# Attention block with soft mixture of experts on 8 cores: three output buffers, transposes two groups ahead, longer cast rows

**Profile.** How to read it: one execution, slowest core, us unless ns; L and a number is a source line. 1 busy time by engine, 2 the same in 40 slices (tenths; PEclk the granted TensorE clock), 3 DMA queues, 4 the chain that set the end, 5 groups by cost and what they waited for, 6 DMA issues and landing times.

```text
span 2264.9 us, 31967 instructions; the slowest of 8 cores (2246.9 to 2264.9 us)
## 1 busy us (share of the span) xinstructions
PE 2013.0 (89%) x10974; PEld 977.2 (43%) x11171; DVE 1053.0 (46%) x1678; ACT 695.3 (31%) x1090; POOL 519.8 (23%) x487
## 2 busy tenths in 40 slices
PE   1598899999999999999999999999999999988464
PEld 0244444444444444444444444444444444444321
DVE  0116446372827254462718263453728172644346
ACT  1121414233141514132241414142331415051246
POOL 4411303022221213031222212030222212131331
PEclk9799999999999999999999999999999999999587
DMA  9945776756566666756565527364452626365376
GB/s 185 178 117 137 199 136 156 165 121 182 125 184 114 188 130 187 149 151 149 123 187 127 177 75 205 93 173 130 118 185 68 193 75 195 80 195 217 114 227 257
DMA packets 92125, 349.14 MB, mean 154 GB/s; under 512 B 8480, under 2 KB 38320, under 8 KB 68032
## 3 DMA queue, kind: packets, MB, share of 16 engines
q1 hardware_dynamic: 57696, 258.70, 34.9%
q0 software_dynamic: 34272, 88.38, 24.6%
HBM read 313.79 MB, written 65.01 MB: 167 GB/s over the span
## 4 chain that ended last, share of the span: by engine, by line
PE 68%; DVE 12%; POOL 6%; issue 6%; ACT 4%; DMA 1%; another core or an unknown queue 1%; SPq 1%; DVEq 0%; ACTq 0%; POOLq 0%
PE ps L604 21%; PE ps L626 10%; PE ps L647 10%; PE ps L674 9%; PE ps L717 4%; DVE bnb L1085 3%; PE ps L663 3%; DVE o_t L1116 3%; POOL rst L366 3%; DVE bnb L1086 3%; PE ps L732 2%; PE ps L689 2%; DVE o_t L1101 2%; POOL accs L406 2%; POOL rst L368 2%
## 5 line engine op out<-in xcount | busy, mean ns | idle before, releaser
L604 PE MATMUL ps<-x_fm,wring 128*128 128x512 bf16 x3010 | 674.8, 382 | 51.3 <-DVE o_t L1101 25.2
L604 PEld LDWEIGHTS ps<-x_fm,wring 128*128 128x128 bf16 x3072 | 300.1, 98 | 420.9 <-issue 66.6
L873 ACT ACTIVATE hA<-ps,colsS 128x512 bf16<-128x512 f32 x256 | 175.9, 687 | 858.2 <-PE ps L604 858.2
L1046 DVE TENSOR_TENSOR v_tm<-ps,b2vS 128x512 bf16<-128x512 f32 x128 | 88.5, 692 | 369.9 <-PE ps L647 369.9
L366 POOL TENSOR_SCALAR rst<-mv 128x1 f32<-128x1 f32 x64 | 83.7, 1307 | 697.0 <-DVE mv L1088 697.0
L626 PE MATMUL ps<-hA,wring 128*128 128x512 bf16 x1007 | 226.8, 381 | 9.4 <-ACT e_t L904 8.3
L689 PE MATMUL ps<-Sbf,hA 128*128 128x512 bf16 x930 | 225.3, 379 | 1.6
L647 PE MATMUL ps<-wring,hB 128*128 128x512 bf16 x1008 | 222.8, 379 | 0.8
L674 PE MATMUL ps<-v_tm,hB 128*128 128x512 bf16 x945 | 208.9, 379 | 0.8
L1071 DVE TENSOR_TENSOR S<-ps,S 128x512 f32<-128x512 f32 x224 | 155.0, 692 | 41.9 <-PE ps L674 41.9
L626 PEld LDWEIGHTS ps<-hA,wring 128*128 128x128 bf16 x1024 | 98.1, 98 | 130.7 <-issue 18.0
(11 more groups left out here) (161 smaller groups left out, 2054.5 us busy)
## 6 DMA issues: line engine op xcount, KB each, us to landing
wring<-wd SPq DMA_DIRECT2D x150, 1024.0 KB, 7.2
x_tm<-x SPq DMA_DIRECT2D x64, 512.0 KB, 10.9
Sbf<-S POOLq DMA_DIRECT2D x15, 2048.0 KB, 13.8
x_fm<-xT POOLq DMA_DIRECT2D x16, 1024.0 KB, 27.7
zdram<-z_t SPq DMA_DIRECT2D x64, 256.0 KB, 3.9
OUT<-wring SPq DMA_DIRECT2D x32, 512.0 KB, 4.3
wd<-wring SPq DMA_DIRECT2D x10, 1024.0 KB, 10.2
w1eb<-w1e POOLq DMA_DIRECT2D x16, 512.0 KB, 29.2
```

Of the source, the lines that this page charges most:

```text
L604: mm = t.matmul(p, w[:, kc, (m % 4) * 128:(m % 4 + 1) * 128], src_x[:, kc, :], start=(kc == 0), stop=(kc == NCH - 1))
L873: sc.activation(out=dst[:, m, :], in_=bank(where[(kind, b, m)]), func=AF.Gelu, bias=bias[:, m:m + 1]).then_inc(done, 1)
L1046: v.tensor_tensor(out=v_tm[:, ti, sl], in0=bank(where[("v", b, m)]), in1=b2v[:, sl], op=ALU.add).then_inc(v_v, 1)
```

**Old kernel.**

| What | Value |
|---|---|
| time, median of 3 | 2259.91 us (2258.54 to 2261.26) |
| the profiled execution's own time | 2266.48 us |
| its span on the slowest core (core 4) | 2264.9 us |
| spans of the eight cores | 2246.9 to 2264.9 us |
| mean granted TensorE clock | 0.956 on core 4, 0.961 to 0.963 on the others |
| TensorE busy | 2013.0 us, 89% |
| VectorE, ScalarE, GpSimd busy | 1053.0, 695.3, 519.8 us |
| 950 to 1080 us, inside the blocks | TensorE busy 124.55 of 130 us, granted clock 0.99 |
| 90 to 160 us, the product M | TensorE busy 49.18 of 70 us, granted clock 0.78 |
| 2200 to 2265 us, the last sums | TensorE 31.54, VectorE 42.83, ScalarE 43.71 of 65 us |

**Reference program.**

```python
def mlp(x, W1, b1, W2, b2): return gelu(x @ W1 + b1) @ W2 + b2

# x: (4, 8192, 1024) float32
q, k, v = (mlp(x, W1, b1, W2, b2) for each of q, k, v)          # 1024 -> 1024 -> 1024
scores = tril(einsum('bid,bjd->bij', q, k) / sqrt(1024 * 2048)) # no softmax: linear attention
out = layernorm(einsum('bij,bjd->bid', scores, v)) * ln_w + ln_b
x = layernorm(x + out)

xn = layernorm(x) * ln_gamma + ln_beta                          # soft mixture of experts
logits = einsum('bnd,des->bnes', l2norm(xn) * scale, l2norm(mu, axis=0))  # 16 experts x 16 slots
dispatch = softmax(logits over tokens' experts); combine = softmax(logits over all slots)
slot_in = einsum('bnd,bnes->besd', xn, dispatch)
slot_out = gelu(slot_in @ w1 + b1) @ w2 + b2                    # per expert, hidden 256
x = layernorm(x + einsum('besd,bnes->bnd', slot_out, combine))
```

**Patch.**

- `o_t` has three buffers instead of two. VectorE evicts the two halves of tile ti+1 (`o_out`) right behind the first norm of tile ti, ahead of `second_norm(ti-1)` and `residual(ti)`.
- The second norm of a block's fourth tile comes after one of the four accumulations `acc_add`, not after all four.
- z's transposes come after six of the eight value groups; the other two stand between transposes and logits. ScalarE copies them out (`z_out`) in the corresponding place.
- The last sums have eight buffers `w_f` instead of four, and the outputs lie elsewhere (`Sbf`).
- x, the weights and mu are laid out in HBM so that a partition's part is one row (16 KB of a weight half, instead of 2 KB rows). The casts go in another order, K0 ahead of x; the norm's and bias rows and the first x tiles are loaded after W2k and W2q have landed.
- The root for mu's norm is taken on ScalarE (Ln, Exp) instead of GpSimd (pow).
- To find room, the squares write over their input or into `hA`, and `b2e` lies in `mu_a`, loaded after the last block.

```diff
-    o_t = sb("o_t", [128, 2, C], F32)
+    o_t = sb("o_t", [128, 3, C], F32)
-    sq_junk = sb("sq_junk", [128, C], BF16)
...
-    w_f = [ring16[:, i * 2048:(i + 1) * 2048].bitcast(F32) for i in range(4)]
-    out_f = [ring16[:, (4 + i) * 2048:(5 + i) * 2048].bitcast(F32) for i in range(4)]
+    w_f = [ring16[:, i * 2048:(i + 1) * 2048].bitcast(F32) for i in range(8)]
+    out_f = [sbf16[:, i * 2048:(i + 1) * 2048].bitcast(F32) for i in range(4)]
...  GpSimd, the casts
-            g.dma_start(out=half(n), in_=src.rearrange("(k p) n -> p k n", p=128)[:, :, c0:c0 + 512]).then_inc(d_wc[n % 4], 16)
+            g.dma_start(out=wring[:, n % 4, :], in_=src).then_inc(d_wc[n % 4], 16)
...
-            g.dma_start(out=x_fm[:, :, :], in_=xT_in.rearrange("(k p) n -> p k n", p=128)[:, :, b * BLK:(b + 1) * BLK]).then_inc(d_x, 16)
+            g.dma_start(out=x_fm[:, :, :], in_=xT_in[b].rearrange("p (k n) -> p k n", n=BLK)).then_inc(d_x, 16)
...
+        cast_half(K0, w1k_in[0])
         load_x(0)
-        cast_half(K0, w1k_in, 0)
...
-        for h in range(2):
-            g.dma_start(out=w2kT[:, :, h * 512:(h + 1) * 512], ...
+        g.dma_start(out=S16[:, 0:NCH * C], in_=w2kT_in).then_inc(d_t, 16)
+        g.dma_start(out=S16[:, NCH * C:2 * NCH * C], in_=w2qT_in).then_inc(d_t, 16)
...
-        g.tensor_tensor(out=mrow, in0=mrow, in1=cm05[:, :].broadcast_to([128, ES]), op=ALU.pow).then_inc(p_mu, 1)
...  SyncE
-        for ti in range(NT):
-            load_tm(0, ti)
         for n in (K0, K1, V0, V1):
             wait_half(s, n)
             store_w(n)
+        s.wait_ge(d_t, 32)
+        for dst, srcc in ((b2v, b2v_in), (lnw, lnw_in), (lnb, lnb_in)):
+            s.dma_start(out=dst[:, :], in_=srcc).then_inc(d_ln, 16)
+        for ti in range(NT):
+            load_tm(0, ti)
...  TensorE, each block
-                hv_groups(b)
+                hv_groups(b, 0, 6)
                 z_transposes(b - 1)
+                hv_groups(b, 6, 8)
                 logit_groups(b - 1)
...  ScalarE
+        load_table(SET_LNEXP)
+        sc.wait_ge(d_c, 16 * 10)
+        sc.activation(out=musq, in_=muf, func=AF.Square).then_inc(a_mu, 1)
+        sc.wait_ge(v_mu, 1)
+        sc.activation(out=mrow, in_=mrow, func=AF.Ln).then_inc(a_mu, 1)
+        sc.wait_ge(a_mu, 2)
+        sc.activation(out=mrow, in_=mrow, func=AF.Exp, scale=-0.5).then_inc(a_mu, 1)
...
-            gelu("hv", b, 4, 8, hv, b1v, pe_hv, a_hv)
+            gelu("hv", b, 4, 6, hv, b1v, pe_hv, a_hv)
+            if b > 0:
+                z_out(b - 1)
+            gelu("hv", b, 6, 8, hv, b1v, pe_hv, a_hv)
...  VectorE, each block
+            o_out(b, 0)
             for ti in range(NT):
                 first_norm(b, ti)
+                if ti + 1 < NT:
+                    o_out(b, ti + 1)
                 if ti > 0:
                     second_norm(b, ti - 1)
-                    own()
                 residual(b, ti)
             if b < last:
-                for jt in range(NT):
+                acc_add(b, 0)
+            second_norm(b, 3)
+            if b < last:
+                for jt in range(1, NT):
                     acc_add(b, jt)
-            second_norm(b, 3)
...  VectorE, the last sums
-            i = tile % 4
+            i = tile % 8
             v.wait_ge(d_zi[b % 4], 32 * (b // 4 + 1))
-            if tile >= 4:
+            if tile >= 8:
                 if i % 2 == 0:
-                    v.wait_ge(a_fo, tile // 2 - 1)
+                    v.wait_ge(a_fo, tile // 2 - 3)
```

More of the change, by code:

```diff
@@ L48, in build_nc @@
     x_in = din("x", [t_tok, C])
[L49 to L55, removed]
+    xT_in = din("xT", [nblk, 128, NCH * BLK])
+    w1k_in = din("w1k", [2, 128, NCH * 512])
+    w1v_in = din("w1v", [2, 128, NCH * 512])
+    w1q_in = din("w1q", [2, 128, NCH * 512])
+    w2v_in = din("w2v", [2, 128, NCH * 512])
+    w2kT_in = din("w2kT", [128, NCH * C])
+    w2qT_in = din("w2qT", [128, NCH * C])
     cols_in = din("cols", [128, 9 * NCH])
@@ L61, in build_nc @@
     ffnscale = din("ffnscale", [128, 1])
-    mu_in = din("mu", [C, ES])
+    mu_in = din("mu", [128, NCH * ES])
     w1e_in = din("w1e", [NE, C, HE])
@@ L141, in build_nc @@
     b1e = sb("b1eS", [128, 2 * NE], F32)
-    b2e = sb("b2eS", [NE, C], BF16)
     scl = sb("sclS", [128, 1], F32)
@@ L171, in build_nc @@
     ceps = sb("ceps", [128, ntile], F32)
-    fin = sb("fin", [128, 4, 8], F32)
-    muf = o_t[:, :, :].rearrange("p a b -> p (a b)").rearrange("p (k e) -> p k e", e=ES)
+    fin = sb("fin", [128, 8, 8], F32)
+    muf16 = o_t[:, 0:2, :].rearrange("p a b -> p (a b)")
+    muf = muf16.rearrange("p (k e) -> p k e", e=ES)
     musq = z_t[:, 0:2, :].rearrange("p a b -> p (a b)").rearrange("p (k e) -> p k e", e=ES)
@@ L207, in build_nc @@
     so = b2v[:, :].bitcast(BF16).rearrange("p (a b) -> p a b", b=C)
+    b2e = mu_a[0:NE, :, :].rearrange("p a b -> p (a b)")[:, 0:C]
     def bdiag(ec, hc):
@@ L217, in build_nc @@
     eT = [zg_t[:, i, 0:ES] for i in range(2)] + [zg_t[:, i, ES:2 * ES] for i in range(2)]
-    w_f = [ring16[:, i * 2048:(i + 1) * 2048].bitcast(F32) for i in range(4)]
-    out_f = [ring16[:, (4 + i) * 2048:(5 + i) * 2048].bitcast(F32) for i in range(4)]
+    w_f = [ring16[:, i * 2048:(i + 1) * 2048].bitcast(F32) for i in range(8)]
+    out_f = [sbf16[:, i * 2048:(i + 1) * 2048].bitcast(F32) for i in range(4)]
     d_c = sem("d_c")
+    d_ln = sem("d_ln")
     d_gb = sem("d_gb")
@@ L239, in build_nc @@
     p_c = sem("p_c")
-    p_mu = sem("p_mu")
     p_xb = sem("p_xb")
@@ L346, in own, with cast_half @@
             g.wait_ge(p_seq, n_seq[0])
-        def cast_half(n, src, c0):
-            g.dma_start(out=half(n), in_=src.rearrange("(k p) n -> p k n", p=128)[:, :, c0:c0 + 512]).then_inc(d_wc[n % 4], 16)
+        def cast_half(n, src):
+            g.dma_start(out=wring[:, n % 4, :], in_=src).then_inc(d_wc[n % 4], 16)
         def load_x(b):
-            g.dma_start(out=x_fm[:, :, :], in_=xT_in.rearrange("(k p) n -> p k n", p=128)[:, :, b * BLK:(b + 1) * BLK]).then_inc(d_x, 16)
+            g.dma_start(out=x_fm[:, :, :], in_=xT_in[b].rearrange("p (k n) -> p k n", n=BLK)).then_inc(d_x, 16)
         def cast_expert(e):
@@ L365, in rstd1 @@
             g.wait_ge(v_mv1, tile + 1)
-            seq(g.tensor_scalar(out=rst[:, par:par + 1], in0=mv1[:, par, 1:2], scalar1=EPS, scalar2=None, op0=ALU.add))
+            seq(g.tensor_scalar(out=rst[:, par:par + 1], in0=mv1[:, par, 1:2], scalar1=1.0, scalar2=EPS,
+                                op0=ALU.mult, op1=ALU.add))
             own()
@@ L387, in length @@
             g.tensor_tensor(out=rl[:, :], in0=rl[:, :], in1=scl[:, :].broadcast_to([128, NT]), op=ALU.mult).then_inc(p_rl, 1)
+        cast_half(K0, w1k_in[0])
         load_x(0)
-        cast_half(K0, w1k_in, 0)
-        cast_half(K1, w1k_in, 512)
-        cast_half(V0, w1v_in, 0)
-        cast_half(V1, w1v_in, 512)
-        for h in range(2):
[L395 to L398, removed]
+        cast_half(K1, w1k_in[1])
+        cast_half(V0, w1v_in[0])
+        cast_half(V1, w1v_in[1])
+        g.dma_start(out=S16[:, 0:NCH * C], in_=w2kT_in).then_inc(d_t, 16)
+        g.dma_start(out=S16[:, NCH * C:2 * NCH * C], in_=w2qT_in).then_inc(d_t, 16)
         g.dma_start(out=gam[:, :], in_=gam_in).then_inc(d_gb, 16)
-        g.dma_start(out=b2e[:, :], in_=b2e_in).then_inc(d_gb, 16)
         g.memset(cm05[:, :], -0.5).then_inc(p_c, 1)
@@ L403, in _ @@
         g.memset(bmu[:, :], 0.0).then_inc(p_c, 1)
-        g.wait_ge(p_c, 1)
-        g.wait_ge(v_mu, 1)
-        g.tensor_tensor(out=mrow, in0=mrow, in1=cm05[:, :].broadcast_to([128, ES]), op=ALU.pow).then_inc(p_mu, 1)
-        g.wait_ge(d_c, 16 * 13)
-        for h, src, c0 in ((Q0, w1q_in, 0), (Q1, w1q_in, 512), (W0, w2v_in, 0), (W1, w2v_in, 512)):
+        g.wait_ge(p_c, 3)
+        g.wait_ge(d_c, 16 * 10)
+        for h, src in ((Q0, w1q_in[0]), (Q1, w1q_in[1]), (W0, w2v_in[0]), (W1, w2v_in[1])):
             wait_half_read(g, h - 4)
             g.wait_ge(d_ws[h % 4], 16 * (h // 4))
-            cast_half(h, src, c0)
+            cast_half(h, src)
+        g.wait_ge(d_ln, 48)
         for b in range(nblk):
@@ L436, in _ @@
         length(last)
+        g.dma_start(out=b2e, in_=b2e_in).then_inc(d_gb, 16)
         g.wait_ge(v_o, 8 * nblk)
@@ L460, in _ @@
         for p in range(nft // 2):
-            q = p % 2
+            q = p % 4
             g.wait_ge(v_fv, p + 1)
@@ L464, in _ @@
                             in1=cm05[:, :].broadcast_to([128, 2]), op=ALU.pow).then_inc(p_fr, 1)
-            if q == 1 and p // 2 + 4 < nfb:
+            if p % 2 == 1 and p // 2 + 4 < nfb:
                 load_in(p // 2 + 4)
@@ L470, in _ @@
     def _(s):
-        s.dma_start(out=muf, in_=mu_in.rearrange("(k p) e -> p k e", p=128)).then_inc(d_c, 16)
-        for dst, srcc in ((ones, ones_in), (cols, cols_in), (scl, ffnscale), (ident, ident_in), (tri, tri_in),
```

(96 more changed lines are left out.)

**After the run.** Change in run time: -4.6%.

The changed kernel takes 2156.24 us (median of 4 runs, 2153.75 to 2157.24) against 2260.59 us for the kernel before: a ratio of 0.9535, 95% interval 0.952 to 0.955, or 104 us less. The forecast was 2140 us, 2100 to 2185.

The account below looks back on a forecast made before the run. TensorE was taken to set the time, busy some 124 of every 130 us in the blocks, leaving its waits to win. Blocks 85, casts 25 and last sums 12 made 122 us, less a few for new waits: 2140 us, between 2100 and 2185.

Parts of the forecast that it names:

- Blocks, 85 us forecast: In the blocks: waits at the key groups (25 us), waits at the logits (36) and the low clock (24) go.
- The two waits: TensorE in the blocks: fifteen waits at the logits, 36 us; fourteen at the next block's key groups, 25.2 us.
- The step that failed: Between transposes and logits: two value groups, about 3.5 us, cover the 2.45 us wait for ScalarE's copy.
- Output out of PSUM one tile ahead, 25 us: Key groups of the next block: output banks come free about 4 us earlier, so 25 us of waits go.
- Low clock, 24 us: Logits: 3.5 us at granted clock 0.54 costs 1.6 us a block, 24 us; it should go with the wait.
- Casts, 25 us: Before the blocks: longer rows, 3.5 MB put off behind w2qT and a root off GpSimd's queue save 25 us.
- Last sums, 12 us: Final sums, 5.26 us a pair: eight buffers take ScalarE's output pass out of the cycle, about 0.8 us x 15.
- The way to be slower: Transposes wait 5 us for z's fourth tile, plus 1.6 us low clock, 15 blocks: 100 us, about 2265 us; chance slower 0.05.

**Why the prediction was right, and where it was not.**

The kernel became 104 us faster, 2260.6 to 2156.2 us; 2140 us had been forecast. The main cause is the place of one norm in VectorE's program. In the kernel before, VectorE did four accumulations of 1.35 us each, which nobody wanted so soon, ahead of the second norm of a block's fourth tile. ScalarE waited 4.71 us for that tile, with finished value groups and the copies of z's transposes queued behind, so TensorE waited 2.45 us at the logits, and in most blocks then ran part of the logits at the lower clock. Moving the norm ahead of three accumulations, alone in the kernel before, took 53 us off (2260.1 to 2207.5 us), by itself half of the gain.

- *Blocks, 85 us forecast.* The size came out, 83.7 us on core 5, but in part by luck. The two waits were named and sized rightly: 37.0 us at the logits and 25.3 us at the key groups went. The low clock was priced too high (below), and two things that the forecast left out made up for it: 3.9 us less of waiting in the first block, and an estimated 5 us for 30 gaps fewer, as a gap costs some 0.16 us more than its idle time.
- *The step that failed* is why the wait at the logits goes: the forecast held that two value groups, set between transposes and logits, cover ScalarE's copy. With the transposes put back behind all value groups and all else kept, the wait stayed away and only 5 to 6 us were lost. The forecast stopped at the engine that the wait named and did not ask what ScalarE itself was waiting for. The two value groups are a second cover: with the norm put back last and the transposes early, the logits did not wait either, but the transposes waited for z, and the kernel took 2179 us.
- *Output out of PSUM one tile ahead, 25 us.* Right: with the eviction put back 23.8 us of waits returned at the key groups, and the time rose by 33 to 38 us, 31 us of it in the blocks of core 5.
- *Low clock, 24 us: mis-sized, 13.5 us on core 5.* It went with the wait, as forecast: in the changed kernel, and with the norm moved alone, the logits take 4.9 us in all 15 blocks. But the forecast took the one block that it had read, with 3.5 us at 0.54, for all 15. In the kernel before, the clock fell in nine of them on seven cores and in 11 on the eighth, core 4, where it cost 21 us, and stayed at 1.00 in the others behind the same wait. The 53 us of the norm moved alone hold 35 us of waits and about 13.5 us of clock.
- *Casts, 25 us: mis-sized, 9 us on core 5.* w2qT landed at 66 us instead of 109. But TensorE now began at 69 us instead of 39, since its first matmul waits for all small loads, and the last, of 1 KB, landed 60.9 us after its issue, with the casts; in the kernel before it took 17.9 us. The forecast counted what the casts gained and did not ask what else shares their queues. With the small loads ahead of the casts the kernel took 2139.9 us, 16 us less. Nor did longer rows raise the rate: the queues moved 182 GB/s in the first 69 us, and 178 GB/s in the first 39 us and 199 in the 48 us after them in the kernel before. What brought w2qT forward is that less was moved ahead of it, by these rates an estimated 12 MB instead of 20. Neither longer rows nor the root on ScalarE was tried alone.
- *Last sums, 12 us: mis-sized, 2.4 us on core 5* and 4 us in the mean of the eight cores (from 1 us more to 8 us less). The pairs did speed up, from 5.26 to 4.3 us. Twice, though, outputs waited for a store that took nearly 13 us beside the gathers of z, with four output buffers as before. With eight of them the kernel took 2147.3 us, 9 us less, and the last sums of core 5 80.4 us instead of 92.7: the 12 us of the forecast.
- *Between blocks and last sums* 3.3 us went on core 5, for which the forecast had no term.
- *The way to be slower*, z's fourth tile not ready at the earlier transposes, was real but the change guards against it: z's fourth tile is written 2.8 us ahead of its transposes (949.3 against 952.0 us in one block). With the norm put back the wait was 1.0 us a block, without a fall of the clock.

On the way that TensorE's clock fell, the Trainium skill (TensorE: Matmul & The Clock Gate, "What's actually happening") says that a clock gate sets the rate by how busy the engine has lately been. The traces agree in so far as the low stretches at the logits came behind a wait and went with it; they also show the same wait without a fall, in six of 15 blocks. On the small loads, the Trainium skill (DMA: Bandwidth & Descriptors, "Queues, rings and completion order") says that a DMA engine takes turns between its queues packet by packet. The runs here show the delay, 60.9 us beside the casts and 2.5 us without, and not its mechanism.

**What to carry to other kernels.**

When a wait names an engine, read that engine's own rows ahead of the release: here TensorE's wait named ScalarE, and the cause was an order on VectorE two steps back. Work that is wanted late (an accumulation for the next block) belongs behind work that another engine queues on, and this one move, made alone, brought half of what the whole change did. When transfers or a stage are sped up, look for the smallest transfer that shares the queues and for the next buffer in line: both took back most of a gain here. And before a cost that was read in one block is multiplied by the number of blocks, count the blocks that have it: the low clock was in nine of 15.

**What the runs showed of the hardware.**

- In the changed kernel the software queue moved the same 88.38 MB in 8896 packets instead of 34272. The time that its packets took, summed over the 16 engines (share x 16 x span), fell only from 8.9 to 8.0 ms, so a packet took about 0.90 us instead of 0.26: a quarter of the packets saved a tenth of the time.
- A 1 KB load landed 2.5 us after its issue with no casts under way, 17.9 us beside casts in 2 KB rows (there issued at 19 us, otherwise at 6), and 60.9 us beside casts in 16 KB rows.
- In the kernel before, the granted clock fell behind a gap of about 2.5 us that followed the transposes, to 0.53 or 0.54 for 3.5 us in the blocks shown, but only in nine of 15 blocks on seven cores and in 11 on core 4; in the others it stayed at 1.00 behind a gap of the same length. With the eviction put back, the 63 matmuls behind a gap between key groups took 13.97 us behind gaps of 1.65 us and 15.66 us, at a clock of 0.89, behind two gaps of 2.0 us on core 0; on core 5 one gap of 2.0 us of two had this effect. The clock stayed at 1.00 behind a gap of 1.28 us among the transposes, and behind transposes with no gap.
